# Cross attention scores that contract over the partitions of their heads only

**Trace summary.** How to read it: one execution, slowest core, us unless ns; L and a number is a source line. 1 busy time by engine, 2 the same in 40 slices (tenths; PEclk the granted TensorE clock), 3 DMA queues, 4 the chain that set the end, 5 groups by cost and what they waited for, 6 DMA issues and landing times.

```text
span 1247.5 us, 26896 instructions
## 1 busy us (share of the span) xinstructions
PE 1141.2 (91%) x8452; PEld 952.8 (76%) x8452; DVE 1032.5 (83%) x3175; ACT 804.2 (64%) x1982; POOL 461.4 (37%) x710
## 2 busy tenths in 40 slices
PE   3758699999998999989998999989998999999797
PEld 2446588888887888878887888878887888877685
DVE  0299999999997999979998799979998799999410
ACT  1244577686867677666766767666767668685542
POOL 2022225344342525235342524334252433534133
PEclk8878899999999999999998999989999999999798
DMA  3042000000101010010101000010101001000000
GB/s 107 24 195 103 5 25 6 8 26 5 29 4 30 2 29 5 9 27 5 29 2 31 4 22 11 6 30 1 32 2 30 5 6 28 5 6 5 1 5 4
DMA packets 23712, 28.33 MB, mean 23 GB/s; under 512 B 14488, under 2 KB 20352, under 8 KB 23296
## 3 DMA queue, kind: packets, MB, share of 16 engines
q1 hardware_dynamic: 22240, 16.63, 5.1%
q10 hardware_dynamic: 1312, 9.73, 1.9%
HBM read 20.83 MB, written 1.84 MB: 18 GB/s over the span
## 4 chain that ended last, share of the span: by engine, by line
PE 60%; DVE 16%; ACT 11%; issue 9%; POOL 2%; SPq 1%; DMA 1%; DVEq 0%; POOLq 0%; ACTq 0%
PE y_ps L829 17%; PE g L763 12%; PE s_ps L763 7%; PE z_ps L763 6%; DVE topn L645 6%; DVE left L653 6%; PE z_ps L841 5%; PE t_ps L815 5%; ACT hid L460 2%; PE g L799 2%; ACT L579 2%; ACT L576 2%; ACT e_all L424 1%; PE g L841 1%; DVE ln_st L683 1%
## 5 line engine op out<-in xcount | busy, mean ns | idle before, releaser
L653 DVE MATCH_REPLACE8 left<-topn,left 128x375 f32<-128x375 f32 x672 | 353.3, 533 | 0.0
L645 DVE MAX8 topn<-left 128x8 f32<-128x375 f32 x672 | 344.4, 540 | 3.8
L328 POOL TENSOR_TENSOR e_all<-e_all,e_left 128x375 f32<-128x375 f32 x224 | 216.5, 988 | 126.1 <-ACT e_left L416 126.1
L829 PE MATMUL y_ps<-ew_s,hid 128*112 128x256 f32 x1024 | 240.3, 385 | 0.0
L399 ACT ACTIVATE pT<-t_ps 125x384 f32<-125x384 f32 x224 | 112.7, 503 | 160.4 <-PE t_ps L815 158.9
L829 PEld LDWEIGHTS y_ps<-ew_s,hid 128*112 128x112 f32 x1024 | 177.0, 179 | 39.6 <-issue 5.2
L639 DVE MAX8 top<-s_ps 128x8 f32<-128x375 f32 x224 | 117.3, 549 | 67.7 <-PE s_ps L763 63.1
L763 PE MATMUL s_ps<-kT,qd 128*128 128x375 f32 x448 | 166.1, 494 | 3.8 <-DMA qd<-attT 3.8
L321 POOL TENSOR_TENSOR nmax<-top,minus_one 128x2 f32<-128x2 f32 x112 | 21.4, 191 | 400.4 <-DVE top L639 400.0
L347 POOL TENSOR_TENSOR hid<-hid,gate_bc 128x448 f32<-128x448 f32 x128 | 141.2, 1135 | 28.6 <-ACT gate_bc L399 28.6
L815 PEld LDWEIGHTS t_ps<-ident,e_all 128*125 128x125 f32 x672 | 102.4, 193 | 49.7 <-issue 31.1
(11 more groups left out here) (128 smaller groups left out, 1556.1 us busy)
## 6 DMA issues: line engine op xcount, KB each, us to landing
ew_s<-in_ew ACTq DMA_DIRECT2D x2, 4096.0 KB
ctxT_s<-in_ctxT SPq DMA_DIRECT2D x16, 375.0 KB, 3.6
qd_self<-qk_s SPq DMA_DIRECT2D x128, 14.0 KB, 1.8
qd<-attT SPq DMA_DIRECT2D x128, 14.0 KB, 1.8
x<-in_x SPq DMA_DIRECT2D x16, 112.0 KB, 2.1
x0T<-in_xT SPq DMA_DIRECT2D x16, 112.0 KB, 2.1
out_x<-xo SPq DMA_DIRECT2D x16, 112.0 KB, 1.9
wqkv_s<-in_wqkv SPq DMA_DIRECT2D x1, 768.0 KB, 4.9
```

The costliest lines, as they stand in the source:

```text
L328: nc.gpsimd.tensor_tensor(e_all[p][:, j, :], e_all[p][:, j, :], e_left[:, j, :], ALU.subtract)\
L645: found[j] = step(nc.vector.max(topn[:, j, :], left[p][:, j, :]))
L653: ins = nc.vector.match_replace(left[p][:, j, :], topn[:, j, :], left[p][:, j, :], LOWEST)
L829: last = nc.tensor.matmul(y_ps[0:T, 0:D], hid[:, e, c, :], ew2_s[:, e, c, :], start=False, stop=(e == NE - 1 and c == HC - 1))
```

**Starting point.**

- median of 3 runs: 1251.7 us (1251.04 to 1258.05)
- span of the profiled execution: 1247.5 us
- PE (TensorE matmul) busy: 1141.2 us, 91%
- PEld (TensorE weight load) busy: 952.8 us, 76%
- DVE (VectorE) busy: 1032.5 us, 83%
- ACT (ScalarE) busy: 804.2 us, 64%
- POOL (GpSimd) busy: 461.4 us, 37%

**Task.**

```python
Q = _split_heads(x @ Wq.T + bq, N_HEADS)            # 16 heads of 16 features
K = _split_heads(knowledge_embeddings @ Wk.T + bk, N_HEADS)
V = _split_heads(knowledge_embeddings @ Wv.T + bv, N_HEADS)
scores = jnp.einsum('bhsd,bhnd->bhsn', Q, K) / SCALE
topk_scores, topk_indices = jax.lax.top_k(scores, 32)
sparse_weights = jax.nn.softmax(topk_scores, axis=-1)
...
context = jnp.einsum('bhsk,bhskd->bhsd', sparse_weights, sel_V)
```

**Modification.** A tile is 128 rows of 112 tokens each head, so it meets two heads, 32 features; depending on where they lie these fit into an aligned block of 32 partitions, of 64, or only in all 128. `rows_of` gives that block. For tiles 0 to 6 of a chunk it is 0:32, 0:64, 32:64, 0:128, 64:96, 64:128, 96:128. Both operands of the score matmul are cut to it. The tiles are taken in another order, so that the two of a pair use different partitions, except for tiles 3 and 10, which are paired with each other; the copy to `pT` puts each tile where it belongs. Number and columns of the matmuls are as before.

```diff
+TILE_ORDER = [0, 2, 4, 6, 1, 5, 3, 10, 8, 12, 7, 9, 11, 13]
...
+def rows_of(t):
+
+    first, last = P * (t % (len(TILE_ORDER) // DC)), P * (t % (len(TILE_ORDER) // DC)) + P - 1
+    lo, hi = HD * (first // T), HD * (last // T) + HD
+    for size in (QUAD, 2 * QUAD, P):
+        if lo // size == (hi - 1) // size:
+            return slice(size * (lo // size), size * (lo // size) + size)
...
             def probs_out(seq, s, j):
                 t = 2 * s + j
                 act.wait_ge(t_filled, seq.at(TILES, t + 1))
-                copy(pT[:, :, P * t:P * t + P],
+                first = P * TILE_ORDER[t]
+                copy(pT[:, :, first:first + P],
                      t_ps[0:KC, 0:KCH * P].rearrange("p (c r) -> p c r", c=KCH)).then_inc(t_drained, 1)
...
                 for j in range(2):
-                    t = 2 * s + j
-                    c = t // TPC
-                    lhs = qd[seq.par][:, c, :, :].rearrange("p h t -> p (h t)")[:, P * (t % TPC):P * (t % TPC) + P]
-                    mm(s_ps[j][:, 0:NK], [(lhs, kT[seq.par][:, c, :])]).then_inc(s_filled[j], 1)
+                    t = TILE_ORDER[2 * s + j]
+                    c, rows = t // TPC, rows_of(t)
+                    lhs = qd[seq.par][rows, c, :, :].rearrange("p h t -> p (h t)")[:, P * (t % TPC):P * (t % TPC) + P]
+                    mm(s_ps[j][:, 0:NK], [(lhs, kT[seq.par][rows, c, :])]).then_inc(s_filled[j], 1)
```

**Predicted.** TensorE was taken to carry most of the path, 60% of the chain of waits. Saving 0.31 us less 0.15 for shape nets 0.16 per pair, 15 us over 96 pairs; 62%, some 9 us, arrive: 1243 us, range 1222 to 1263.

**Effect.** Faster: a run takes 1.4% less time than it did.

The kernel takes 1234.25 us (median of 4 runs, 1231.27 to 1235.54) where the kernel before takes 1251.72 us. The ratio is 0.9859, with a 95% interval of 0.9826 to 0.9893, so 1.4% or 17.5 us are gained, and the gain is clear of noise.

A forecast was written before the change was run, and what follows sets the result against it.

The forecast's parts named there:

- the overlap: Score matmuls of a pair: second of one tile meets first of the next, 0.95 us instead of 1.26, 0.31 saved.
- Complete overlap: Score matmuls of both tiles fully at once: 0.63 us a pair, 0.48 net saved, 28 us in all, 1223 us.
- the change of shape: TensorE's array changes shape twice per pair of score tiles: about 0.15 us for in and out together.
- No overlap, 1261 to 1272 us: Score tiles never stream together; shape and exposed weight loads cost 0.15 to 0.35 us a pair; slower by over 1%: chance 0.21.
- 62% of the saving: Score matmuls: 87 us on the chain of waits of 141 us for 112 pairs, so about 62% reaches the end.
- VectorE's 63.1 us of waiting for scores: VectorE's waits for scores, 63.1 us, taken to point the same way as the share of a saving that reaches the end.

**Why the prediction was right in direction and too small in size.**

**The cause.** The kernel gains because the score matmuls of the two tiles of a pair run at the same time. With the operands cut as in the changed kernel, but in an order in which the tiles of a pair share partitions, the kernel took 1281.1 us instead of 1234.25; with the new order but uncut operands, 1249.15 us. The kernel before took 1249.85 us beside these two. Neither the smaller contraction nor the order brings anything.

**Direction and range.** The prediction expected 1243 us, 9 us faster, in a range of 1222 to 1263 us. The time is 1234.25 us: faster, in the range, with twice the gain. It had given a gain of over 1% a chance of 0.38, less than the 0.41 for a time within 1%.

**The term that was mis-sized: the overlap.** The prediction reasoned that matmuls start one after another, and that the second matmul of one tile would only meet the first of the next: three steps instead of four, 0.95 us and 0.31 us saved. That step failed. The trace shows both tiles' first matmuls starting 7 ns apart and both second ones 7 ns apart, 419 ns after. Two steps remain of four. With operands cut alike, a pair without overlap takes 1.455 us and one with overlap 0.83 us, so overlap saves 0.625 us, two of four steps of 0.317 us. Complete overlap stood beside the forecast as a case of its own, with 0.63 us for a pair, 0.15 us for the change of shape and 1223 us; the overlap came out so, and the price of the shape, 0.385 us, is what the case had too low. The Trainium skill, page "TensorE: Matmul & The Clock Gate", section "Part 3: Packing small matmuls — row/col tiling", describes matmuls in different tiles of the array as running concurrently, with some 4 ns for each tile from start to start; the 7 ns here are close to it. Reading the order from the narrow matmuls of the attention output was the weak place: 42 and 28 ns for each also fit other arrangements, and the trace before held no matmuls of this shape.

**The second term: the change of shape.** The prediction took 0.15 us for a pair, in and out, from one group of two matmuls over 8 partitions, 0.61 us against 2 x 3.64/16 us for full ones. The runs show 0.19 us inside the pair and 0.19 us around it, 0.385 us in all: 0.09 us ahead, 0.10 us in the first step, 0.09 us in the last and 0.10 us behind. The trace of the kernel before held nearly this price already. The 16 matmuls that served as the yardstick stand right behind the group and contain part of it; 16 matmuls of the same shape elsewhere in its chain take less:

```profile
638.03 3.45 PE y_ps L829 x16
```

At 3.45/16 us each, the two and the 16 behind them would take 3.88 us; they took 0.61 + 3.64 = 4.25, so 0.37 us is the price, not 0.15. The weight loads show where it arises: behind a cut pair the next load waits 0.53 us and starts with its matmul, while without a change of shape it is hidden under the matmuls before. By the Trainium skill, page "TensorEngine Tiling (Array Packing)", section "Key Properties", a change of the tiling mode drains TensorE; the loads here agree, also for the change from 32 to 64 partitions within a pair.

**The two errors cancel in part.** The overlap saved 0.31 us more than predicted, the shape cost 0.235 us more. Measured net is 0.625 - 0.385 = 0.24 us per pair, 0.16 were predicted. Over 96 pairs that is 23 us instead of 15. That the time lies inside the range owes something to this. "No overlap, 1261 to 1272 us", named as the strongest way to a slower kernel, is what the cut pairs with meeting partitions came to, and that way costs even more, 1281.1 us, because shape was undersized.

**What arrives.** The prediction let 62% of the saving reach the end, the share of the score matmuls that lay on the chain of waits. 17.5 of 23 us are 76%; with the interval of the gain, 13.4 to 21.8 us, anything from 58% to 95% fits, so this term is not shown to be wrong. The arrival differs from pair to pair: in a sequence from the middle of the loop, the distances between the pairs shrink by 0.94 us in all. The second pair brings 0.25 us of it, the third and the fifth 0.58 together, the seventh 0.12, the first and the sixth nothing. With the operands of the third and the fifth pair uncut again, the kernel gained 8.4 us, about half of 17.5.

Most of what is missing turned into waits of TensorE for ScalarE, which has no less to do than before. Waits of TensorE (line, releaser: us in total, times, longest), first before, then after:

```profile
PE t_ps L815 <- ACT pT L399: 11.6, 18, 4.4
...
PE g L779 <- ACT kT L480: 2.4, 3, 1.5
```

```profile
PE t_ps L826 <- ACT pT L409: 18.4, 19, 4.1
...
PE g L790 <- ACT kT L491: 7.6, 15, 2.3
```

Transposes wait longer until ScalarE has emptied `t_ps` into `pT`, and the transposes of `x1`, what the self attention hands on, wait until it has copied the keys out of their bank, in 15 places where there were 3: 12 us more in all. That is nearly what lies between the 27.2 us by which TensorE's busy time fell and the 14.1 us by which the span of the profiled execution did (1247.5 to 1233.4).

The timeline of TensorE shows both at the same places of the two kernels. First the kernel before, at its first and behind its sixth pair:

```profile
604.74 1.43 PE L763 MATMUL s_ps<-kT,qd 128*128 128x375 f32 x4
606.52 0.56 PE L815 MATMUL t_ps<-ident,e_all 128*125 128x128 f32 x3 [0.36 <-ACT pT L399]
...
659.26 1.93 PE L763 MATMUL g<-x2T,ew_s 128*128 128x112 f32 x16
661.33 0.41 PE L779 MATMUL g<-ident,x 112*128 112x112 f32 x2
```

Then the changed kernel:

```profile
597.36 0.90 PE L774 MATMUL s_ps<-kT,qd 32*128 32x375 f32 x4
599.05 0.56 PE L826 MATMUL t_ps<-ident,e_all 128*125 128x128 f32 x3 [0.79 <-ACT pT L409]
...
650.74 1.93 PE L774 MATMUL g<-x2T,ew_s 128*128 128x112 f32 x16
653.04 0.41 PE L790 MATMUL g<-ident,x 112*128 112x112 f32 x2 [0.38 <-ACT kT L491]
```

At the first pair the transposes waited for ScalarE before the change too, 0.36 us; they now wait 0.79 us, and the whole saving of this pair is gone. Behind the sixth, the two transposes follow 2.30 us after the start of the 16 matmuls, where they followed after 2.07, which takes back that pair's 0.24 us. The kernel before records no wait there, but ScalarE's copies of the keys already led to these transposes in its chain:

```profile
660.25 1.04 ACT kT L480 x2
661.29 0.04 issue
661.33 0.41 PE g L779 x2
```

**What did not happen.** The prediction also pointed to VectorE's 63.1 us of waiting for scores. They are 64.3 us now. From the first start of a pair to the semaphore signal, the first tile of a cut pair takes 0.91 us where it took 0.81, the second 0.95 us where it took 1.44; and it is the first that VectorE needs to begin. The gain came through TensorE's time, not through an earlier start of VectorE. Nor did the gain come from the clock: the mean of the granted one is 0.959 before and 0.954 after.

**What to carry to other kernels.**

When a contraction fills only part of the partitions, cutting the operands alone is a loss (2.5% here); in these runs it paid only where the matmul next to it uses other partitions (here it also writes another PSUM bank), and cost least where both have the same number of partitions. The price of a change of shape can be read from any such group in the trace before, if the work behind the group is counted in. Count per group what overlap saves against one change of shape in and out, here 0.625 against 0.385 us for two tiles of 375 columns in float32: the first should shrink with the columns and the second need not, so for narrow matmuls the balance may tip, which was not tried. Then look, pair by pair, at which engine empties the banks: where TensorE already waits for it or nearly so, the saved time comes back as waiting. Here two of six pairs brought nothing for this reason.

**What the runs showed of the hardware that was not expected.**

Two float32 matmuls of different tiles start together even though each tile has two of them: the starts are 0, 7, 419, 426 ns. The second matmul of one tile does not hold up the first of the next.

The price of a changed number of partitions is spread over four places: about 0.09 us ahead of the group, 0.10 us in its first step (419 ns instead of 317), 0.09 us in its last (about 0.40 us to the next work), 0.10 us behind. The group of two matmuls over 8 partitions in the kernel before cost about as much, 0.37 us in its chain. A change from 32 to 64 partitions in the middle of a pair costs another 0.19 us (1.65 us instead of 1.455). A matmul over 32 or 64 partitions is no faster than one over 128: between two that meet, away from the changes, the starts lie 315 to 320 ns apart in either case.
